# Down-projections as three f16 products each, and two small VectorE operations in another form

## The diff under test

The FFN unit's product now lands in one of three f32 buffers `hidf`; ScalarE copies it to `hidh` (f16) and GpSimd writes the rest to `hidl` (f16). The transformed W2 is kept as halves `w2h` (ScalarE) and `w2l` (VectorE) in the bytes of the former `w2f`. A down-projection is 8 times three f16 products in place of 8 f32 products. The halves of Wo's first group lie over `xqf`, once the first eight FFN units have read it. The shift is one `tensor_scalar` that reads two rows of three columns with a stride and writes three of two; of its six results, two are used. The guard is a `tensor_reduce` with max over a pair (value, `DEN_MIN`) and no longer doubles; the halving moves into the scale of the values' copies.

```diff
-        w2f = sb("w2f", [P, FC, HID], F32)
+        w2s = sb("w2s", [P, FC * HID], F32)
+        w2h, w2l = (w2s[:, n * FC * HID // 2:(n + 1) * FC * HID // 2].bitcast(F16).rearrange("p (f d) -> p f d", f=FC)
+                    for n in range(2))
...
-        wo_first = sb("wo_first", [P, HG * HID], F32)
+        wo_first = xqf[:, :, :].rearrange("p k s -> p (k s)")
...
-        st = sb("st", [P, 2, 10], F32)
-        nm = sb("nm", [P, 2, 2], F32)
-        den, rden = sb("den", [P, 2, 2], F32), sb("rden", [P, 4, 2], F32)
+        st = sb("st", [P, 2, 16], F32)
+        nm = sb("nm", [P, 2, 9], F32)
+        den, rden = sb("den", [P, 2, 2, 2], F32), sb("rden", [P, 4, 2], F32)
+        larger = sb("larger", [P, 2, 2], F32)
...
-        hid = sb("hid", [P, HALVES * FC, HW], F32)
-        c_cv = hid[:, HALVES * FC - 1, :].rearrange(by_tile, e=ET)
+        hidh, hidl = sb("hidh", [P, HALVES * FC, HW], F16), sb("hidl", [P, HALVES * FC, HW], F16)
+        HB = 3
+        c_cv = sums[:, 0, :].rearrange(by_tile, e=ET)
+        hidf = sb("hidf", [P, HB, HW], F32)
...
+            def hidden_low(n):
+
+                half, j = up_of(n)
+                pool.wait_ge(hid_hi, n + 1)
+                pool.tensor_tensor(hidl[:, half * FC + j, :], hidf[:, n % HB, :], hidh[:, half * FC + j, :],
+                                   ALU.subtract).then_inc(hid_lo, 1)
...
+            pool.memset(st[:, :, :], 0.0).then_inc(small_set, 1)
+            pool.memset(den[:, :, :, :], DEN_MIN).then_inc(small_set, 1)
...
+            for n in range(3):
+                hidden_low(n)
             rotate(2)
+            hidden_low(3)
             rotate(3)
             k_scale(3)
             rotate(4)
             for k in range(KC):
                 weights_low(0, 2, k)
+            hidden_low(4)
...
+                if m and m - 1 in STEPS[FFU]:
+                    hidden_low(STEPS[FFU].index(m - 1))
...
                 act.activation(vf[:, j, :, :].rearrange("p h d -> p (h d)"), bank_of(VAL, n)[:, :],
-                               ACT.Copy).then_inc(v_done, 1)
+                               ACT.Copy, scale=0.5).then_inc(v_done, 1)
...
+                if g == 0:
+
+                    act.wait_ge(proj_done, PLACE[FFU, HALVES * FC // 2 - 1] + 1)
...
-                act.activation(w2f[:, 2 * n:2 * n + 2, :].rearrange("p a b -> p (a b)"), bank_of(HAD, n)[:, :],
-                               ACT.Copy).then_inc(had_done, 1)
+                act.activation(w2h[:, 2 * n:2 * n + 2, :].rearrange("p a b -> p (a b)"), bank_of(HAD, n)[:, :],
+                               ACT.Copy).then_inc(w2_hi, 1)
+
+            def hidden_high(n):
+
+                half, j = up_of(n)
+                act.wait_ge(hid_done, n + 1)
+                act.activation(hidh[:, half * FC + j, :], hidf[:, n % HB, :], ACT.Copy).then_inc(hid_hi, 1)
...
+                if m and m - 1 in STEPS[FFU]:
+                    hidden_high(STEPS[FFU].index(m - 1))
...
-                dve.tensor_scalar(nm[:, i, :], st[:, i, 0:9:8], 0.1 * NEG, nrq[:, q % QB, h:h + 1], ALU.max,
+                two_threes = st[:, i, :].rearrange("p (a b) -> p a b", a=2)[:, :, 0:3]
+                three_twos = nm[:, i, :].rearrange("p (a b) -> p a b", a=3)[:, :, 0:2]
+                dve.tensor_scalar(three_twos, two_threes, 0.1 * NEG, nrq[:, q % QB, h:h + 1], ALU.max,
                                   ALU.mult).then_inc(max_done, 1)
...
-                dve.tensor_scalar(den[:, i, :], den[:, i, :], DEN_MIN, 2.0, ALU.max, ALU.mult).then_inc(den_done, 1)
+                dve.tensor_reduce(larger[:, i, :], den[:, i, :, :], AX.X, ALU.max).then_inc(den_done, 1)
...
-                dve.reciprocal(rden[:, m % HG, :], den[:, m % 2, :]).then_inc(sel_done, 1)
+                dve.reciprocal(rden[:, m % HG, :], larger[:, m % 2, :]).then_inc(sel_done, 1)
...
-                dve.tensor_tensor(hid[:, half * FC + j, :], f_a[:, :], bank_[:, HW:2 * HW], ALU.mult).then_inc(hid_done, 1)
+                if n >= HB:
+
+                    dve.wait_ge(hid_lo, n - HB + 1)
+                dve.tensor_tensor(hidf[:, n % HB, :], f_a[:, :], bank_[:, HW:2 * HW], ALU.mult).then_inc(hid_done, 1)
+
+            def hadamard_low(n):
+                dve.wait_ge(w2_hi, n + 1)
+                rows = slice(2 * n, 2 * n + 2)
+                dve.tensor_tensor(w2l[:, rows, :].rearrange("p a b -> p (a b)"), bank_of(HAD, n)[:, :],
+                                  w2h[:, rows, :].rearrange("p a b -> p (a b)"), ALU.subtract).then_inc(had_done, 1)
...
-                pe.wait_ge(hid_done, HALVES * FC)
+                pe.wait_ge(hid_lo, HALVES * FC)
                 pe.wait_ge(had_done, KC * FF // W)
                 for j in range(FC):
-                    ins = pe.matmul(bank_[:, 0:HID], hid[:, t // HT * FC + j, rows], w2f[:, j, :], start=(j == 0), stop=(j == FC - 1))
+                    to = t // HT * FC + j
+                    ins = split_product(bank_[:, 0:HID], (hidh[:, to, rows], hidl[:, to, rows]), (w2h[:, j, :], w2l[:, j, :]),
+                                        j == 0, j == FC - 1)
```

More of the change, by code:

```diff
@@ L215, in program @@
         ctx_f = sb("ctx_f", [P, HG, P], F32)
-        wo_first = sb("wo_first", [P, HG * HID], F32)
+        wo_first = xqf[:, :, :].rearrange("p k s -> p (k s)")
         ctx_h, ctx_l = (sml[:, n * W:n * W + W].bitcast(F16).rearrange("p (b h s) -> p b h s", b=2, h=HG) for n in range(2))
         def output_halves(g):
-            of = wof[:, (g - 1) * HG:g * HG, :].rearrange("p h d -> p (h d)") if g else wo_first[:, :]
+            of = wof[:, (g - 1) * HG:g * HG, :].rearrange("p h d -> p (h d)") if g else wo_first
             return of.bitcast(F16).rearrange("p (n h d) -> p n h d", n=2, h=HG)
@@ L232, in program @@
                           ("s", ET)))
-        early_w2f = w2f[:, :, :].rearrange("p f d -> p (f d)")
+        early_w2f = w2s[:, :]
         def scrap(name, rows=P):
@@ L305, in program @@
         set_done, tabk_ready, tabq_ready = sem("set_done"), sem("tabk_ready"), sem("tabq_ready")
+        small_set = sem("small_set")
         had_step, had_done = sem("had_step"), sem("had_done")
         up_hi, up_lo = sem("up_hi"), sem("up_lo")
+        hid_hi, hid_lo, w2_hi = sem("hid_hi"), sem("hid_lo"), sem("w2_hi")
         plain_one, plain_done = sem("plain_one"), sem("plain_done")
@@ L687, in exps @@
                                scale=rq[:, q % QB, h:h + 1])
-                act.activation(prob[:, h, C:W], sloc[:, i, :], EXP, bias=nm[:, i, 1:2],
-                               scale=rq[:, q % QB, h:h + 1], accum_out=den[:, i, 1:2]).then_inc(exp_done, 1)
+                act.activation(prob[:, h, C:W], sloc[:, i, :], EXP, bias=nm[:, i, 4:5],
+                               scale=rq[:, q % QB, h:h + 1], accum_out=den[:, i, 1, 0:1]).then_inc(exp_done, 1)
             def scale(m):
@@ L809, in compressed_values @@
                 act.activation(cvf[:, :, :], X[:, 0:C].rearrange("p (e d) -> p e d", e=ET),
-                               ACT.Copy).then_inc(cv_done, 1)
+                               ACT.Copy, scale=0.5).then_inc(cv_done, 1)
             def plain_weights():
@@ L841, in _ @@
             plain_weights()
+            hidden_high(0)
+            hidden_high(1)
             copy_entries()
@@ L844, in _ @@
             high(1)
+            hidden_high(2)
             squares(2)
@@ L860, in _ @@
             factors(3)
+            hidden_high(3)
+            hidden_high(4)
             squares(4)
@@ L959, in top8 @@
                     dve.wait_ge(q_negated, q + 1)
+                if m == 0:
+                    dve.wait_ge(small_set, 2)
                 by_itself(dve)
@@ L984, in select @@
                 dve.scalar_tensor_tensor(prob[:, h, 0:ns], marked[:, i, 0:ns], 0.5 * PICKED, SC[m % 3][:, 0:ns],
-                                         ALU.is_ge, ALU.mult, accum_out=den[:, i, 0:1]).then_inc(sum_sel, 1)
+                                         ALU.is_ge, ALU.mult, accum_out=den[:, i, 0, 0:1]).then_inc(sum_sel, 1)
             def guard(m):
@@ L1191, in _ @@
                         low(n)
-                    elif kind in (FFU, DOWN):
-                        {FFU: hidden, DOWN: gating}[kind](n)
+                    elif kind in (HAD, FFU, DOWN):
+                        {HAD: hadamard_low, FFU: hidden, DOWN: gating}[kind](n)
                     elif kind == WOUT:
```

## The computation

```python
def ffn(x, W1, W2, W3):
    hidden = silu(x @ W1.T) * (x @ W3.T)      # 1024 wide
    return fwht(hidden) @ W2.T                # fwht(h) = h H / sqrt(1024)

xn = layernorm(x)
# in attention, per head and query row, sc: scores of compressed entries, sl: of the local window
tv, ti = top_k(sc, 8); sel = tv > NEG / 2
m = max(tv)
e = exp(tv - m) * sel
ctx_sparse = (e / maximum(sum(e), 1e-9)) @ cv[ti]
ctx_local = softmax(sl) @ lv
s = ((ctx_sparse + ctx_local) * 0.5) @ Wo + bo
out = x + s * silu(ffn(xn))
```

## Where the time went without the edit

| what | before |
|---|---|
| device time, median of 3 runs | 325.03 us (324.89 to 325.7) |
| profiled execution | 324.81 us, span of the slowest core 323.0 us |
| TensorE (PE) busy | 298.5 us, 92% |
| VectorE (DVE) busy | 246.8 us, 76% |
| ScalarE (ACT) busy | 240.6 us, 74% |
| GpSimd (POOL) busy | 210.6 us, 65% |
| ScalarE copy 128x512 f32 (L759), mean | 540 ns |
| GpSimd subtraction 128x512 to f16 (L461), mean | 1163 ns |
| VectorE sum 128x512 (L905), mean | 679 ns |

### Its profile

The page is one execution under the profiler, slowest core; times in us unless marked ns, Lnnn a source line. Parts: engine busy times, 40 slices in busy tenths (PEclk is TensorE's granted clock), DMA queues, the critical chain, the costliest instruction groups (busy, mean ns, idle before and its releaser), DMA issues.

```text
span 323.0 us, 7080 instructions; the slowest of 8 cores (318.3 to 323.0 us)
## 1 busy us (share of the span) xinstructions
PE 298.5 (92%) x2202; PEld 238.7 (74%) x2202; DVE 246.8 (76%) x881; ACT 240.6 (74%) x632; POOL 210.6 (65%) x295
## 2 busy tenths in 40 slices
PE   8399978889998999999989899989999999999986
PEld 8388864657875878786768677657888777998774
DVE  0887546879997788779998999968798859776553
ACT  1245545799899798989797797978987769686660
POOL 2227524978887474649989999968877556551360
PEclk9899998999999999999999999999999999999999
DMA  6996260212300020006200200020000000000000
GB/s 145 307 318 228 67 260 1 66 35 67 94 5 3 0 68 0 17 19 229 67 2 0 69 0 31 13 91 1 0 2 3 0 2 1 3 0 19 0 19 32
DMA packets 6565, 18.45 MB, mean 57 GB/s; under 512 B 608, under 2 KB 2784, under 8 KB 6016
## 3 DMA queue, kind: packets, MB, share of 16 engines
q1 hardware_dynamic: 6528, 18.00, 18.0%
HBM read 17.48 MB, written 0.52 MB: 56 GB/s over the span
## 4 chain that ended last, share of the span: by engine, by line
PE 64%; DVE 20%; ACT 6%; issue 5%; POOL 3%; DMA 2%; DVEq 0%; POOLq 0%; ACTq 0%
PE proj L1215 23%; PE context L1302 10%; PE score L1215 7%; PE turn L1284 4%; PE proj L1427 4%; PE proj L1416 4%; DVE den L990 3%; PE proj L1252 3%; DMA wof<-x 2%; DVE ss L910 2%; DVE y L905 2%; DVE ctx_f L951 2%; DVE nm L977 1%; DVE prob L984 1%; PE proj L1391 1%
## 5 line engine op out<-in xcount | busy, mean ns | idle before, releaser
L481 POOL TENSOR_TENSOR y<-rot 128x256 f32<-128x256 f32 x36 | 26.4, 732 | 45.6 <-ACT sq L630 44.4
L759 ACT ACTIVATE pt<-turn 128x512 f32<-128x512 f32 (+1 forms) x61 | 32.9, 540 | 23.4 <-PE turn L1284 23.4
L473 POOL TENSOR_TENSOR rot<-y,tabc 128x256 f32<-128x256 f32 x36 | 26.2, 729 | 19.3 <-DVE y L905 14.9
L1302 PE MATMUL context<-pt,vf 128*128 128x128 f32 x252 | 38.4, 275 | 0.0
L688 ACT ACTIVATE prob<-sloc,nm,rq 128x256 f32<-128x256 f32 x64 | 38.2, 596 | 0.0
L500 POOL TENSOR_SCALAR prob<-prob,rden 128x256 f32<-128x256 f32 x64 | 30.9, 482 | 8.6 <-DVE rden L994 8.6
L1284 PE MATMUL turn<-cs,prob 128*128 128x128 f32 x215 | 33.6, 273 | 0.6 <-ACT pt L759 0.5
L461 POOL TENSOR_TENSOR wcl<-wst,wch 128x512 f16<-128x512 f32 x24 | 27.8, 1163 | 8.4 <-ACT wch L623 8.4
L1302 PEld LDWEIGHTS context<-pt,vf 128*128 128x128 f32 x252 | 33.2, 192 | 0.0
L1302 PE MATMUL context<-pt,cvf 128*128 128x128 f32 x190 | 32.0, 277 | 1.0 <-ACT pt L759 1.0
L1215 PE MATMUL proj<-wch,xnh 128*128 128x512 f16 x80 | 30.8, 385 | 1.5 <-DVE y L905 0.8
(11 more groups left out here) (182 smaller groups left out, 907.6 us busy)
## 6 DMA issues: line engine op xcount, KB each, us to landing
wst<-wqkv SPq DMA_DIRECT2D x12, 512.0 KB, 3.8
qkb_in<-qkb SPq DMA_DIRECT2D x8, 256.0 KB, 3.2
wof<-wo SPq DMA_DIRECT2D x1, 2048.0 KB, 8.2
stage<-w1t SPq DMA_DIRECT2D x1, 1024.0 KB, 15.5
stage<-w3t SPq DMA_DIRECT2D x1, 1024.0 KB, 17.0
stage<-w2t SPq DMA_DIRECT2D x1, 1024.0 KB, 6.5
wof<-x SPq DMA_DIRECT2D x1, 640.0 KB, 7.0
w2f<-tables SPq DMA_DIRECT2D x1, 528.0 KB, 12.9
```

The lines of the kernel that those rows point to most:

```text
L759: act.activation(pt[:, i, 0:cols], turned_bank(m)[:, 0:cols], ACT.Copy).then_inc(pt_ready, 1)
L1302: ins = pe.matmul(to[:, h * P:h * P + P], v, pt[:, i, cols], start=(n == 0), stop=(n == len(jobs) - 1))
```

## Timing with the edit

New time over old: 1.005, so close to no change.

The changed kernel is slower, not faster: 326.60, 326.74 and 327.27 us, against 325.37 us (median of six) for the kernel before; the ratio is 1.005, 95% interval 1.0033 to 1.0068.

What follows compares the result with a forecast made beforehand. From 80 to 310 us it took TensorE (down-projections) and a nearly as full VectorE (steps per head) as bounds. 325.0 - 3.3 (down-projections) - 8.5 (shift and guard) + 2 (start, ScalarE) = 315 us, range 308 to 320.

Steps and rivals of the forecast that it cites:

- The down-projections give 3.3 us: Four down-projections on the path: 24 f16 products take 2.62 us against 3.45 us in f32, 0.83 us less each.
- Shift and guard drop to about 150 ns and free 37 us of VectorE: Steps per head: 64 of each, at 429 and 454 ns, fall to about 150 ns, like the reciprocal on two columns.
- they had waited for GpSimd: Shift and guard on VectorE: their time beyond the reciprocal's 151 ns is waiting for the port that GpSimd holds.
- the stretch where GpSimd is full would gain least: From 170 us, GpSimd busy 29.69 of 30 us: least gain per freed us, since GpSimd is then the limit.
- Two thirds of their 13 us on the chain of waits come off, 8 to 9 us: Shift and guard lines, 3% and 1% of the span: 8 to 9 us go, the rest reappears as TensorE or ScalarE waits.
- The five FFN units in the start cost 1 us: Five of sixteen added copies and subtractions lie in the start; one or two delay the first keys: plus 1 us.
- ScalarE, more loaded, costs 1 us: ScalarE, 240.6 us busy, gets 16 copies of about 0.35 us and becomes the next limit: plus 1 us.
- The strongest way to slower: 50 to 140 us: f16 halves delay release of projection banks 1 us per step, 11 steps; 328 us; slower given 0.03.

## Looking back

### Why the prediction was wrong

The prediction was 315 us, with 93% for faster; it came out 0.5% slower than before, 326.6 to 327.3 us, outside its range of 308 to 320.

**The main cause of the slower time is one place in GpSimd's queue at the start.** The subtraction that makes the low half of FFN unit 3 stands ahead of a rotation of keys that the first tiles need. It waits for a ScalarE copy that stands behind other copies and comes at 55.4 us, so the rotation, ready to run some 3 us earlier, starts at 56.5. TensorE idles for 3.7 us, then the granted clock is a mean 0.66 over five microseconds, and six products of 128x512 take twice their time. Tiles 0 to 2 take 13.42 us in place of 9.14 (8.75 on the seven other cores). With that subtraction put behind the rotations and nothing else changed, they take 8.75 us and the kernel 321.43 and 321.98 us: faster than before by 3 to 4 us. That is still outside the forecast range, and the rest of the miss lies in what the cheaper shift and guard were worth (third point below).

Point by point:

- *The down-projections give 3.3 us.* Right. With the new shift and guard in both kernels, the stretch that holds the four down-projections took 48.92 us with f32 products and 45.60 with f16 ones, 3.32 us less.
- *Shift and guard drop to about 150 ns and free 37 us of VectorE.* Nearly right: 199 and 152 ns, 56.6 us down to 22.5. That they had waited for GpSimd was right too: guards that began while GpSimd was idle took 0.15 to 0.17 us, the others 0.60 on average, and the longest, 2.13 us, lies over a GpSimd subtraction of 2.14 us. That the stretch where GpSimd is full would gain least was wrong: with the new shift and guard alone tiles 26 to 38, which lie there, gained 0.3 us, tiles 14 to 26 0.9 us, and tiles 2 to 14, where GpSimd has room, nothing (0.02 us).
- *Two thirds of their 13 us on the chain of waits come off, 8 to 9 us.* This is the largest miss. With the new shift and guard alone the kernel ran at 0.9954 of before, 1.5 us; put back into the changed kernel, the old forms cost 1.8 us. The share of a line on the chain says which engine happened to be last, not what the end moves by when it is gone. The trace before had the warning: TensorE was busy 28 of 30 us beside a VectorE busy 26 to 29. Once VectorE was free, ScalarE took its place on the chain (6% to 14%) at almost the same step times. From the kernel with the new forms alone, taking 5.1 us of work from TensorE gave 1.8 us in tiles 2 to 50, 8.8 from ScalarE 0.45, 4.1 from GpSimd 0.8. So no single engine took over; that the steps pass through several engines in turn, each close behind VectorE, fits these runs but is not proven by one that lightens two of them.
- *The five FFN units in the start cost 1 us.* The second miss, and the one that turned the sign: it cost 4.3 us on the slowest core and 4.7 on the others. The prediction named the delay of the first keys and gave it 1 us, but it did not follow what each added operation waits for in its queue and what stands behind it. Of the 4.7 us, 3.0 are TensorE's longer idling, and some 1.6 are products that then ran at the lower clock, which the prediction did not count.
- *ScalarE, more loaded, costs 1 us.* Right in kind and size within the later steps: tiles 2 to 14, where about six of the eleven later units are halved, took 53.73 us with the halves and 52.16 without, 1.6 us. Five of these six steps are 0.30 to 0.33 us longer, and the chain of waits passes through four of ScalarE's copies (0.40 us each) and through none of GpSimd's subtractions (0.67 us) in them, which points to ScalarE; no run took away one of the two alone. (The copy was estimated from a mean of 540 ns given for 128x512; that mean is over two widths, and 128x512 takes 590 ns.)
- *The strongest way to slower was the halves holding up the projection banks for 1 us in each of 11 steps, to 328 us.* The halves were the cause and the size was near, but not that way: the later steps lost 1.6 us in all, and most of the loss sits ahead of them, in front of the rotation. That 326.6 to 327.3 us came near 328 is chance.

By terms: the forms gave 1.5 us and not 8.5, the start cost 4 to 5 us and not 1, and each other term was within 0.6 us. That is 7 and 3 to 4 of the 11.7 us between the forecast and the median of 326.7 us.

### What to carry to other kernels

When work is inserted into an in-order queue, follow for each inserted instruction what it waits for and which instruction behind it is needed first; a subtraction of 0.67 us whose result nothing needed yet cost 4.3 us by standing in front of a rotation. A line's share on the chain of waits is no estimate of what its removal gives: read beside it how full the other engines are in the same stretch; where they too are busy 76 to 99% of it, as here, 13 us on the chain were worth 1.5. Marking the start of one instruction per tile in two traces, and taking differences, shows to 0.1 us, on most cores, where a change gains and where it loses, when the total hides both.

### What the runs showed of the hardware

- A `tensor_scalar` on two f32 columns in SBUF (the guard) took 155 to 2130 ns over the kernel, and no more than 170 ns where it began beside an idle GpSimd. Another (the shift, 429 ns on average on two columns) took 194 to 211 ns in every tile when it read two rows of three columns and wrote three of two, though it handled three times the elements; a `tensor_reduce` over a pair took 148 to 159 ns. The Trainium skill, "VectorE: DVE Perf Modes", "The perf-mode tier table (the rule you actually need)", gives f32 `tensor_scalar` from SBUF a doubled rate and `tensor_reduce` none; the operation that waited here is one that the page lets run at the doubled rate. The runs do not show modes, only that the form that waited was slower on average on so few columns; the shift in its new form is a `tensor_scalar` too and did not wait, and why was not tested.
- GpSimd's own operations did not get faster when VectorE no longer waited with them: a scaling of 128x256 took 482 ns before and 479 after. Beside a VectorE subtraction of 128x1024 with both inputs in SBUF, though, two such scalings took 1.39 and 1.45 us: here GpSimd was the one that waited.
- After 3.72 us without work, TensorE's six products of 128x512 took 2.56 us in place of 1.29 to 1.31, at granted clock 0.66 on average; the products of the first 0.9 us behind the gap still ran at their full pace. With an idle gap of 0.74 us at the same point the clock stayed at 1.00.
